# Second attention: the norm of tiles 4 to 15 on POOL instead of DVE, and three reader-less products per tile taken out

**Profile.** The page is one execution under the profiler, slowest core; times in us unless marked ns, Lnnn a source line. Parts: engine busy times, 40 slices in busy tenths (PEclk is TensorE's granted clock), DMA queues, the critical chain, the costliest instruction groups (busy, mean ns, idle before and its releaser), DMA issues.

```text
span 552.6 us, 14203 instructions
## 1 busy us (share of the span) xinstructions
PE 440.9 (80%) x5019; PEld 353.2 (64%) x5019; DVE 451.7 (82%) x997; ACT 308.1 (56%) x743; POOL 236.1 (43%) x333
## 2 busy tenths in 40 slices
PE   2487876861699999999999965988998883778684
PEld 2477775551289999999998953677777762332242
DVE  2488888678859988999889835699999987989894
ACT  2377777540034455435544551799999996365560
POOL 6011110003737555555555367488888851000044
PEclk9699999785899999999999986699999997799997
DMA  8256553140012213121231149500000000000013
GB/s 245 104 207 203 200 199 123 58 148 1 19 31 68 66 58 119 58 66 58 64 112 56 49 129 157 97 18 14 19 19 19 20 1 1 2 0 0 1 48 105
DMA packets 25505, 40.92 MB, mean 74 GB/s; under 512 B 3488, under 2 KB 20160, under 8 KB 25472
## 3 DMA queue, kind: packets, MB, share of 16 engines
q1 hardware_dynamic: 17024, 24.97, 13.8%
q0 software_dynamic: 7680, 15.47, 10.7%
q10 hardware_dynamic: 768, 0.09, 0.1%
HBM read 31.22 MB, written 9.31 MB: 73 GB/s over the span
## 4 chain that ended last, share of the span: by engine, by line
PE 38%; DVE 24%; ACT 16%; issue 12%; DMA 4%; POOL 2%; DVEq 2%; SPq 1%; ACTq 0%; POOLq 0%
PE ps L723 17%; PE ps L734 7%; ACT region_w L1057 5%; ACT region_w L1066 3%; DVE nm L1452 2%; ACT region_w L967 2%; DMA xs<-in_x 2%; DVE region_w L1556 2%; PE ps L630 2%; PE ps L635 2%; DVE region_w L1459 1%; DVE region_w L1578 1%; PE ps L604 1%; PE ps L712 1%; PE ps L805 1%
## 5 line engine op out<-in xcount | busy, mean ns | idle before, releaser
L723 PE MATMUL ps<-region_r,region_x 128*128 128x128 f16 x1872 | 112.0, 220 | 3.7 <-DVE region_x L1366 2.1
L723 PEld LDWEIGHTS ps<-region_r,region_x 128*128 128x128 f16 x1872 | 108.5, 98 | 5.8 <-issue 3.0
L1057 ACT ACTIVATE region_w<-ps,nm 128x128 f32<-128x128 f32 x256 | 77.0, 434 | 6.9 <-DVE nm L1452 6.9
L487 POOL DMA_INDIRECT planes<-region_r,dest_i x39 | 50.6, 1297 | 67.9 <-DVE region_r L1359 67.9
L995 ACT ACTIVATE region_r<-ps 128x512 f32<-128x512 f32 x39 | 23.3, 597 | 75.5 <-PE ps L723 75.5
L734 PE MATMUL ps<-region_r 128*128 128x256 f16 x468 | 57.5, 273 | 1.9 <-DVE region_r L1354 1.9
L1459 DVE TENSOR_TENSOR region_w<-ps,region_w 128x512 f16<-128x512 f32 x64 | 43.9, 685 | 6.8 <-ACT region_w L1066 4.6
L480 POOL DMA_INDIRECT xg_in<-rows_kept,source_i x39 | 40.2, 1032 | 20.2 <-issue 10.7
L734 PEld LDWEIGHTS ps<-region_r 128*128 128x128 f16 x468 | 44.1, 98 | 6.5 <-DVE region_r L1372 2.1
L1452 DVE TENSOR_REDUCE nm<-ps 128x4 f32<-128x512 f32 x64 | 43.4, 680 | 5.4 <-PE ps L805 5.4
L1066 ACT CAST region_w<-ps 128x512 f16<-128x512 f32 x64 | 42.5, 664 | 3.5 <-PE ps L815 3.4
(11 more groups left out here) (250 smaller groups left out, 1006.9 us busy)
## 6 DMA issues: line engine op xcount, KB each, us to landing
region_x<-in_experts SPq DMA_DIRECT2D x16, 768.0 KB, 4.4
xs<-in_x SPq DMA_DIRECT2D x4, 512.0 KB, 9.2
region_r<-in_ctxT POOLq DMA_DIRECT2D x16, 128.0 KB, 3.4
rows_kept<-region_x SPq DMA_DIRECT2D x16, 128.0 KB, 1.7
region_w<-in_ctxT SPq DMA_DIRECT2D x16, 128.0 KB, 2.1
out_x<-region_r SPq DMA_DIRECT2D x16, 128.0 KB, 1.7
xs<-planes POOLq DMA_DIRECT2D x2, 768.0 KB, 10.2
region_x<-planes SPq DMA_DIRECT2D x4, 256.0 KB, 3.5
```

The costliest lines, as they stand in the source:

```text
L487: pool.indirect_dma_start(out=planes[:, :], in_=y_out[:, n % 2, :], in_offset=None, out_offset=bass.IndirectOffsetOnAxis(ap=dest_i[:, n:n ...
L723: last = mm(bank(1 + 2 * k.p + n // HC)[:, n % HC * P:(n % HC + 1) * P], w[:, c, n * P:(n + 1) * P], xgT[:, k.p, (a + c) * P:(a + c + 1) * P],
L1057: last = act.activation(pr1[:, s % 2, j * P:(j + 1) * P], bank(4 + s)[:, j * P:(j + 1) * P], ACT.Exp, bias=nm1[:, s, j:j + 1])
```

**Starting point.**

| | before |
|---|---|
| time, median of 3 runs (lowest to highest) | 553.58 us (549.74 to 557.68) |
| profiled execution: its own time, its span | 554.48 us, 552.6 us |
| busy share of the span: PE, DVE, ACT, POOL | 80%, 82%, 56%, 43% |
| stretch 425 to 435 us, busy us of 10: PE, DVE, ACT, POOL | 9.29, 9.67, 9.54, 8.63 |
| granted TensorE clock, 365 to 455 us | 1.00 in every stretch of 10 us |
| granted TensorE clock, 455 to 465 us and 465 to 475 us | 0.83 and 0.50 |

**Task.**

```python
def _L1_xattn_ref(k, q, v, Wk, Wq, Wv):      # 16 heads of 16
    kh = jnp.einsum('bshd,ed->bshe', kh, Wk)
    qh = jnp.einsum('bshd,ed->bshe', qh, Wq)
    vh = jnp.einsum('bshd,ed->bshe', vh, Wv)
    scores = jnp.einsum('bqhd,bkhd->bhqk', qh, kh) / np.sqrt(D_HEAD)
    attn = jax.nn.softmax(scores, axis=-1)
    out = jnp.einsum('bhqk,bkhd->bqhd', attn, vh)
...
x = x + _L1_xattn_ref(ctx_1024, _layernorm(x, axis=-1), ctx_1024, Wk, Wq, Wv)
```

**Change tried.** POOL gets a stage `c_scaled` that computes the norm of tiles 4 to 15 behind its `c_power` of the same tile; DVE keeps the norm of tiles 0 to 3. PE no longer issues the product ahead of `c_values` of steps 1 to 3 (48 products in all).

```diff
-            steps(pool, T, [(2, values), (0, add), (4, c_power), (3, later_keys)], peel=T)
+            def c_scaled(k):
+                if k.t < FIRST:
+                    return
+                pool.wait_ge(c_rs, k.t - FIRST + 1)
+                pool.wait_ge(c_tr, k.t)
+                nc.gpsimd.tensor_scalar(xn[:, 0, :], xs[:, k.t, :], moment[:, k.t, 0:1], rstd3[:, k.t:k.t + 1],
+                                        ALU.subtract, ALU.mult).then_inc(c_xn, 1)
+
+            steps(pool, T, [(2, values), (0, add), (4, c_power), (4, c_scaled), (3, later_keys)], peel=T)
...
             def c_values(s):
                 def step(k):
-                    if s > 0:
-                        idle_products(1, bank(k.p)[:, NH * (DH + 1):BLK], gate_row[:, 0:BLK - NH * (DH + 1)])
                     pe.wait_ge(c_tl, k.t * 4 + (s + 1))
...
             def c_norm(k):
-                at_least(dve, c_tr, k.t)
                 if k.t < FIRST:
+                    at_least(dve, c_tr, k.t)
                     if k.t == 0:
                         dve.wait_ge(ln3_pw, 1)
                     normalise(xn[:, 0, :], k).then_inc(c_xn, 1)
-                else:
-                    dve.wait_ge(c_rs, k.t - FIRST + 1)
-                    ts(xn[:, 0, :], xs[:, k.t, :], moment[:, k.t, 0:1], rstd3[:, k.t:k.t + 1],
-                       ALU.subtract, ALU.mult).then_inc(c_xn, 1)
```

**Effect.** The kernel now needs 2.8% more time.

The kernel took 570.07 us, median of 4 runs (565.72 to 572.07), against 554.67 us (549.74 to 557.68, also 4 runs) on the same chip: ratio 1.0276, 95% interval 1.0175 to 1.0377. It is slower by about 15 us. The profiled execution took 568.54 us, its span is 566.9 us.

What follows compares the result with a forecast made beforehand. ACT and DVE were taken to bound the second attention's loop at 7.15 us; 0 to -1.2 us inside it and a few tenths at its ends, likeliest -0.6 us, gave 553.0 us, range 548.5 to 557.0.

Steps and rivals of the forecast that it cites:

- ACT and DVE close the loop at 7.15 us, and the norm is not on it: Second attention: ACT's 5.21 us plus DVE's 1.94 us make the loop; moving the norm saves at most 1.2 us.
- The norm costs POOL about 0.72 us, by its addition of the same size; POOL waits about 1 us per tile and its keys are due one tile later, so it fits: POOL, second attention: the moved norm takes about 0.72 us per tile and fits into about 1 us of waiting.
- The products are worth about 0, since nobody waits for PE: PE, second attention: removing three products, 0.8 us per tile, is worth about 0, as ACT and DVE hardly wait.
- The strongest way to slower: PE, second attention: without the products clock falls to 0.50, three or four tiles approach 11 us, about 567 us, chance 0.08.

**Why the prediction was wrong.**

The main cause: with the norm, POOL needs 7.44 us per tile where the loop gives it 7.17, so its keys fall behind until PE waits for them, 0.2 to 0.5 us at a time; with the three products gone PE has less to do as well, and its granted clock drops from 1.00 to 0.50 four times in the loop, for 54.6 us in all. A tile then takes 8.1 to 9.7 us instead of 7.2. With the change whole but 0.72 us of other work moved from POOL to DVE, the kernel lost 0.5% instead of 2.8%, with the clock at 1.00 and no wait for keys inside the loop.

- *ACT and DVE close the loop at 7.15 us, and the norm is not on it.* This held. With the norm on POOL and the products kept, tiles at full clock took 7.17 us as before, so DVE's relief of 0.40 us per tile bought nothing.
- *The norm costs POOL about 0.72 us, by its addition of the same size; POOL waits about 1 us per tile and its keys are due one tile later, so it fits.* This step failed, by a mis-sized term. The norm took 1.24 us, each of twelve pieces between 1.233 and 1.252, against 0.72 for the addition. 7.17 us less the 0.97 us of waiting is 6.20 us of work, and with 1.24 that makes the 7.44 us measured from one tile's keys to the next; with 0.72 it would have been 6.92, below 7.17. The keys did not have a tile's slack either: before the change they were done 1.4 to 1.6 us ahead of PE's use. A norm of 1.24 us in front of them takes nearly all of that, and a lap 0.27 us too long soon takes the rest. The norm on POOL with the products kept cost 0.8% (0.4% to 1.1%), with six waits of PE for keys and two falls of the clock, 6.8 us in all.
- *The products are worth about 0, since nobody waits for PE.* For the time at full clock this held: with them alone taken out the kernel took 557.18 us, ratio 1.0023 (0.9992 to 1.0055). But once PE waited for keys they were worth much: with the norm on POOL in both cases, the three products made the difference between ratio 1.0276 (1.0175 to 1.0377) and 1.0078 (1.0043 to 1.0113). One product per tile put back, just ahead of the wait for keys, gave 1.0172 (1.0106 to 1.0237). That they help by keeping PE busy fits, but no run separates it from their place.
- *The strongest way to slower: the clock falls to 0.50, PE's work approaches 11 us, 567 us.* That is what came, under a chance of 0.08 for anything slower by over 2%. I let it hang on the products alone, and alone they don't do it. PE's modelled busy time in a half-clock tile was 9.46 us, not 11, and nine of 13 tiles lost clock, not three or four. The missing link was POOL.

The Trainium skill, "GPSIMD Engine Reference", section "3.1 Elementwise — side-by-side cycle accounting", has GPSIMD about twice as slow as the vector engine at an addition (4497 against 2293 ns for 2048 fp32 elements). The addition here roughly agrees: 0.72 us on POOL and, where it was moved there, 0.41 on DVE, 1.8 times. The norm, a tensor_scalar with two per-partition operands, is three times as slow (1.24 against 0.40 us), so the ratio of the addition doesn't hold for it.

The Trainium skill, "TensorE: Matmul & The Clock Gate", section "A second HAM failure mode: psum-queue depth-cycling", tells of a kernel in which frequent short idles between groups of matmuls made the clock swing between both levels. The changed kernel's trace agrees: no wait of PE's matmuls in the loop exceeds 0.8 us, and the clock fell four times. Short idles alone don't suffice here, as the kernel before has waits of up to 0.71 us and kept 1.00.

Two things stay open. Which single gap tips the clock is not shown. In the three traces in which PE waits for keys inside the loop (the whole change, the norm alone, the whole change with one product put back), seven of eight falls start 0.7 to 2.0 us behind the start of the products that waited, but behind ten of the seventeen waits there is no fall. And without any such wait the clock fell once with the products taken out alone, once with every other norm on POOL, and twice with the keys ahead of the norm. The second is why the low clock lasted 10 to 31 us in some falls and 3.4 us in others; this, more than the number of falls, sets the loss (54.6 us at 0.50 in the whole change, 6.8 with the products kept, 34.1 with one put back).

**What to carry to other kernels.**

Before work is moved to a helper engine, add up that engine's whole lap, with the moved operation priced by the same form of instruction on that engine, and compare it with the loop's period: an engine that is not on the chain becomes the chain once its lap is longer, and slack only delays that. Read the slack from the trace too, from the end of the helper's work to its first use: here it was 1.4 to 1.6 us, not a tile. Filler work on PE may look free, as here, where taking it out alone changed the time by 0.2%; test it together with every other change that opens a gap on PE, since the two cost 0.8% and 0.2% apart and 2.8% together. And where a changed kernel's matmuls are fewer but busier, read the granted clock first.

**What the runs showed of the hardware.**

The same norm over 128x256 f32 takes 0.40 us on DVE and 1.24 us on POOL, while POOL adds two such tiles in 0.72 us. With the addition moved to DVE the norm on POOL took 1.45 us in the mean; why was not tested. At clock 0.50 a tile of this loop keeps PE busy almost without a break (9.46 of 9.62 us), and yet the low clock can last: 20 us on end in the changed kernel (417.5 to 438.0 us), and 31 us in the kernel with one product put back (389.5 to 420.3 us).
